# Attention regrouped: score, transpose and PV work of eight tiles placed anew on every engine

### Which function is being tuned?

```python
q = x_q @ W_q
kv = x_kv @ W_kv
k, v = (kv[..., :C], kv[..., C:])
...
attn = jnp.einsum('bhqd,bhkd->bhqk', q, k)
attn = attn + position_bias
attn = attn / SCALE
attn = jax.nn.softmax(attn, axis=-1)
y = jnp.einsum('bhqk,bhkd->bhqd', attn, v)
y = y.transpose(0, 2, 1, 3).reshape(B, Tq, C)
return y @ W_proj
...
x = x + jnp.tanh(g_xattn[0]) * _L0_xattn_ref(_layernorm(x, axis=-1), ctx_1024, ...)
x = x + jnp.tanh(g_ffn[0]) * _L0_ffn_ref(_layernorm(x, axis=-1), ...)
```

### What was edited?

In attention all engines get a new order for the eight tiles of a group. TensorE transposes seven or more tiles behind the scores and does the transposes by halves among the scores. PV of a group comes in two bursts of four key blocks. The PSUM copies are dealt by tile: eight halves of a group to ScalarE and eight to VectorE, by the two lists. The three PSUM banks of the transposes rotate without a break, for which the loop over heads has three heads in its body. At the edges, TensorE does 36 transposes before its first product; the scores of eight tiles (four before) are made among the last projections; the end of attention, the first loads and splits of the feed-forward layer and the last z2 transposes are placed anew. The functions of ScalarE, then VectorE, then TensorE:

```diff
+def by_threes(eng, n, body):
+
+    body(0)
+    body(1)
+    with eng.Fori(0, (n - 4) // 3) as i:
+        for k in range(3):
+            body(3 * i + (2 + k), (2 + k) % 3)
+    body(n - 2)
     body(n - 1)
...
-        LAG = 4
         NX = 8
         TILES = B * NQ
         ALL = H * TILES
-        PV0 = NQ + LAG + 1
-        KEYS_AT = ((), (0, 1), (), (2, 3), (), (4, 5), (), (6, 7))
+
+        ACT_COPIES = ((0, 0), (0, 1), (1, 0), (1, 1), (2, 1), (5, 0), (7, 0), (7, 1))
+        DVE_COPIES = ((2, 0), (3, 0), (3, 1), (4, 0), (4, 1), (5, 1), (6, 0), (6, 1))
...
-        def pT_bank(j, half):
-
-            return 4 + (2 * j + half) % 3
+        def pT_bank(h3, j, half):
+
+            return 4 + (2 * TILES * h3 + 2 * j + half) % 3
+
+        def outside(h, j):
+
+            return isinstance(h, int) and not 0 <= TILES * h + j < ALL
+
+        def half_tile(h, h3, j, half):
+
+            b, qt = j % TILES // NQ, j % NQ
+            return (probsT[:, b % 2, half * 4:half * 4 + 4, qt * P:(qt + 1) * P],
+                    bank[:, pT_bank(h3, j, half), :].rearrange("p (k q) -> p k q", q=P))
 
...
+            def heads(h, h3=None):
+                h3 = h % 3 if h3 is None else h3
+                for g in range(B):
+                    t = NQ * g
+                    for j in range(t - 9, t - 4):
+                        late_exponent(h, j)
+                    copy_half(h, h3, t - 11, 0)
+                    late_exponent(h, t - 4)
+                    take_output(h, g - 3)
+                    copy_half(h, h3, t - 9, 0)
+                    copy_half(h, h3, t - 9, 1)
+                    copy_half(h, h3, t - 8, 0)
+                    copy_half(h, h3, t - 8, 1)
+                    store_output(h, g - 3)
+                    copy_half(h, h3, t - 7, 0)
+                    copy_half(h, h3, t - 7, 1)
+                    late_exponent(h, t - 3)
+                    copy_half(h, h3, t - 6, 1)
+                    late_exponent(h, t - 2)
                     if is_last(h, H):
-                        if j % 8 == 2:
-                            ct = j // 8
-                            if ct == 0:
-                                act.wait_ge(wp_loaded, 16)
-                            copy(wp_hi[:, ct, :], wp_raw[:, ct, :]).then_inc(wp_hi_ready, 1)
-                        if j >= TILES - CT:
-                            ct = j - (TILES - CT)
-                            if ct == 0:
-                                act.wait_ge(y_loaded[0], 32)
-                            copy(y_hl[:, 0, 0, ct, :], y[:, 0, ct, :]).then_inc(y_hi_first, 1)
-
-            repeat(act, H, heads)
+                        split_wp(g)
+
+            by_threes(act, H, heads)
...
+                if isinstance(n, int):
+                    wait_count(dve, pT_ready, 2 * (n - NX + 1))
+                    dve.wait_ge(scores_ready, n + 1)
+                else:
+                    turned, scored = dve.to_reg(2 * (n - NX + 1)), dve.to_reg(n + 1)
+                    dve.wait_ge(scores_ready, 1)
+                    dve.wait_ge(pT_ready, turned)
+                    dve.wait_ge(scores_ready, scored)
...
+            def heads(h, h3=None, only=None):
+                h3 = h % 3 if h3 is None else h3
+                for g in range(B) if only is None else (only,):
+                    t = NQ * g
+                    seam = isinstance(h, int) and h == 0
+                    for j in range(t - 2, t + 1):
+                        if not (seam and j < NQ):
+                            add_bias(h, j)
+                    copy_half(h, h3, t - 6, 0)
+                    for j in range(t + 1, t + 3):
+                        if not (seam and j < NQ):
+                            add_bias(h, j)
+                    copy_half(h, h3, t - 5, 0)
+                    copy_half(h, h3, t - 5, 1)
+                    copy_half(h, h3, t - 4, 0)
+                    copy_half(h, h3, t - 4, 1)
+                    for j in range(t + 3, t + 5):
+                        if not (seam and j < NQ):
+                            add_bias(h, j)
+                    copy_half(h, h3, t - 3, 1)
+                    copy_half(h, h3, t - 2, 0)
+                    if not (seam and t + 5 < NQ):
+                        add_bias(h, t + 5)
+                    copy_half(h, h3, t - 2, 1)
+
+            by_threes(dve, H, heads)
...
+            def spin():
+
+                pe.wait_ge(ident_ready, 2)
+                for _ in range(36):
+                    pe.transpose(bank[:, 0, 0:P], ident[:, :], ident[:, :])
...
-            def bank_free(n, j, half):
-                u = 2 * j + half
-                before = u - 3 if u >= 3 else (63, 61, 62)[u] - 2 * TILES
-                tile = n - j + before // 2
-                if not (isinstance(tile, int) and tile < 0):
-                    pe.wait_ge(act_copied if before % 2 else dve_copied, tile + 1)
-
-            def transposes(n, j):
-                pe.wait_ge(normalised, n + 1)
-                for half in range(2):
-                    bank_free(n, j, half)
-                    for k in range(4):
-                        kt = 4 * half + k
-                        last = pe.transpose(bank[:, pT_bank(j, half), k * P:(k + 1) * P],
-                                            xs[:, j % NX, kt * P:(kt + 1) * P], ident[:, :])
-                    last.then_inc(pT_ready, 1)
-
-            def outputs(group, b, kt, h):
-                if kt == 0:
-                    pe.wait_ge(dve_copied, NQ * (group + 1))
-                    pe.wait_ge(act_copied, NQ * (group + 1))
-                    pe.wait_ge(v_loaded[b], 16 * (h + 1))
-                    wait_count(pe, y_taken, group)
-                for q in range(4):
-                    last = pe.matmul(bank[DH * q:DH * q + DH, Y_BANK, 0:QW], v_sb[:, b, kt, :],
-                                     probsT[:, b % 2, kt, q * QW:(q + 1) * QW],
-                                     start=(kt == 0), stop=(kt == NKT - 1))
-                if kt == NKT - 1:
-                    last.then_inc(pv_ready, 1)
-
-            def outputs_at(h, j):
-                back = j - PV0
-                h_of = h if back >= 0 else h - 1
-                b, at_ = (back % TILES) // NQ, back % NQ
-                for kt in KEYS_AT[at_]:
-                    outputs(B * h_of + b, b, kt, h_of)
-
-            def heads(h):
-                for j in range(TILES):
-                    n = TILES * h + j
-                    if isinstance(h, int) and n < LAG:
-                        continue
-                    if isinstance(h, int) and n == LAG:
-
-                        pe.wait_ge(dve_out, 2 * CT * NT)
-                    scores(n, j, h)
-                    if not (isinstance(h, int) and n < PV0):
-                        outputs_at(h, j)
-                    transposes(n - LAG, (j - LAG) % TILES)
-
-            repeat(pe, H, heads)
+            def bank_free(h, j, half):
+
+                j, half = j + (half - 3) // 2, (half - 3) % 2
+                if outside(h, j):
+                    return
+                group = NQ * (B * h + j // NQ)
+                if (j % NQ, half) in ACT_COPIES:
+                    pe.wait_ge(act_copied, group + ACT_COPIES.index((j % NQ, half)) + 1)
+                else:
+                    pe.wait_ge(dve_copied, group + DVE_COPIES.index((j % NQ, half)) + 1)
+
+            def turn(h, h3, j, half):
+                if outside(h, j):
+                    return
+                if isinstance(h, int) and TILES * h + j == 0 and half == 0:
+
+                    pe.wait_ge(dve_out, 2 * CT * NT)
+                if half == 0:
+                    pe.wait_ge(normalised, TILES * h + j + 1)
+                bank_free(h, j, half)
+                for k in range(4):
+                    kt = 4 * half + k
+                    last = pe.transpose(bank[:, pT_bank(h3, j, half), k * P:(k + 1) * P],
+                                        xs[:, j % NX, kt * P:(kt + 1) * P], ident[:, :])
+                last.then_inc(pT_ready, 1)
+
+            def outputs(h, b, keys):
+                if outside(h, NQ * b):
+                    return
+                group = B * h + b
+                for kt in keys:
+                    if kt == 0:
+                        pe.wait_ge(dve_copied, NQ * (group + 1))
+                        pe.wait_ge(act_copied, NQ * (group + 1))
+                        pe.wait_ge(v_loaded[b % B], 16 * (h + b // B + 1))
+                        wait_count(pe, y_taken, group)
+                    for q in range(4):
+                        last = pe.matmul(bank[DH * q:DH * q + DH, Y_BANK, 0:QW], v_sb[:, b % B, kt, :],
+                                         probsT[:, b % 2, kt, q * QW:(q + 1) * QW],
+                                         start=(kt == 0), stop=(kt == NKT - 1))
+                    if kt == NKT - 1:
+                        last.then_inc(pv_ready, 1)
+
+            def heads(h, h3=None, only=None):
+                h3 = h % 3 if h3 is None else h3
```

(192 more changed lines are left out.)

106 lines of the change are left out of this document (56 added, 50 removed).

### What did one profiled run look like?

One profiled execution on the slowest core, in us unless ns is written; L12 is line 12 of the kernel. 1 busy time (PEld: TensorE's weight loads), 2 busy tenths in 40 slices (PEclk: granted clock), 3 DMA queues, 4 the chain that ended last, 5 costly groups with the idle time before them and its releaser, 6 DMA issues.

```text
span 2129.7 us, 42445 instructions
## 1 busy us (share of the span) xinstructions
PE 2075.4 (97%) x14112; PEld 1605.0 (75%) x14112; DVE 1491.6 (70%) x2312; ACT 1188.3 (56%) x2083; POOL 929.3 (44%) x894
## 2 busy tenths in 40 slices
PE   8998999999999999999999999989999999999999
PEld 6886876767767776767767766878888887888887
DVE  6443459999999999999999995454556644556554
ACT  3222258888888898888889894322222221222222
POOL 1111227777777777777777775660101101011010
PEclk9999999999999999999999999999999999999999
DMA  8577366645555654555565434973434434344241
GB/s 285 208 249 248 131 220 185 167 121 137 156 161 147 177 159 120 140 158 157 154 175 158 115 101 158 318 300 99 156 109 146 158 100 145 111 146 162 98 132 60
DMA packets 163397, 342.03 MB, mean 161 GB/s; under 512 B 19442, under 2 KB 52210, under 8 KB 161266
## 3 DMA queue, kind: packets, MB, share of 16 engines
q1 hardware_dynamic: 115714, 265.39, 41.1%
q10 hardware_dynamic: 47600, 75.52, 10.0%
HBM read 265.34 MB, written 75.50 MB: 160 GB/s over the span
## 4 chain that ended last, share of the span: by engine, by line
PE 91%; issue 3%; DVE 2%; ACT 2%; DMA 1%; POOL 1%; ACTq 0%; DVEq 0%; SPq 0%; POOLq 0%
PE bank L1049 22%; PE bank L1163 16%; PE bank L1178 16%; PE bank L1060 12%; PE bank L979 11%; PE bank L967 9%; PE bank L1099 4%; DMA q_scr<-qk_out 1%; ACT xs L547 1%; PE bank L1126 1%; ACT probsT L513 1%; POOL z L486 1%; PE bank L1014 1%; PE bank L990 1%; DVE xs L784 0%
## 5 line engine op out<-in xcount | busy, mean ns | idle before, releaser
L784 DVE CUSTOM_DVE_ANT_0 xs<-bank,bias_sb 128x1024 f32<-128x1024 f32 x512 | 624.2, 1219 | 72.4 <-PE bank L979 72.4
L547 ACT ACTIVATE xs<-xs,exp_bias 128x1024 f32<-128x1024 f32 x512 | 588.7, 1150 | 110.5 <-DVE exp_bias L784 105.8
L454 POOL TENSOR_SCALAR xs<-xs,inv_sum 128x1024 f32<-128x1024 f32 x512 | 570.5, 1127 | 41.4 <-POOL inv_sum L450 38.2
L1049 PEld LDWEIGHTS bank<-ident,xs 128*128 128x128 f32 x4096 | 457.8, 141 | 164.1 <-POOL xs L454 84.8
L1049 PE MATMUL bank<-ident,xs 128*128 128x128 f32 x4096 | 546.1, 276 | 20.1 <-ACT probsT L513 15.7
L708 ACT ACTIVATE h_full<-bank,b_sb 128x512 f32<-128x512 f32 x128 | 88.2, 689 | 521.4 <-PE bank L1163 521.4
L979 PE MATMUL bank<-pack 128*128 128x512 f32 x1024 | 363.8, 436 | 2.4 <-DVE qk_out L774 2.4
L844 DVE COPY probsT<-bank 128x512 f32<-128x512 f32 x512 | 351.3, 686 | 20.5 <-PE bank L1049 20.4
L1163 PE MATMUL bank<-zT_u,w_hi 128*128 128x512 f32 x1024 | 317.3, 391 | 3.2 <-issue 3.0
L936 DVE TENSOR_TENSOR h_lo<-h_full,h_hi 128x512 fp32r<-128x512 f32 x128 | 95.9, 749 | 309.4 <-ACT h_hi L711 309.3
L513 ACT ACTIVATE probsT<-bank 128x512 f32<-128x512 f32 x512 | 297.2, 580 | 9.3 <-PE bank L1049 9.3
(11 more groups left out here) (99 smaller groups left out, 2190.2 us busy)
## 6 DMA issues: line engine op xcount, KB each, us to landing
bias_sb<-bias SPq DMA_DIRECT2D x128, 512.0 KB, 5.5
pack<-q_scr SPq DMA_DIRECT2D x128, 256.0 KB, 4.8
pack<-k_scr SPq DMA_DIRECT2D x128, 256.0 KB, 5.3
w_raw<-W1c SPq DMA_DIRECT2D x128, 256.0 KB, 2.7
w_raw<-W SPq DMA_DIRECT2D x128, 256.0 KB, 2.9
k_scr<-qk_out ACTq DMA_DIRECT2D x32, 512.0 KB, 3.5
q_scr<-qk_out ACTq DMA_DIRECT2D x32, 512.0 KB, 7.3
xin<-x SPq DMA_DIRECT2D x8, 1024.0 KB, 6.7
```

The lines of the kernel that those rows point to most:

```text
L454: pool.tensor_scalar(xs[:, k, :], xs[:, k, :], inv_sum[:, k:k + 1], 0.0, ALU.mult, ALU.add).then_inc(normalised, 1)
L547: act.activation(xs[:, i, :], xs[:, i, :], ACT.Exp, bias=exp_bias[:, i:i + 1], scale=-1.0, accum_out=row_sum[:, i:i + 1]).then_inc(exp_rea ...
L784: dve.tensor_tensor_reduce(out=xs[:, j % NX, :], in0=scores_bank(j), in1=bias_sb[:, qt, :], scale=-INV_SCALE, scalar=3.4e38, op0=ALU.add, ...
L1049: last = pe.transpose(bank[:, pT_bank(j, half), k * P:(k + 1) * P], xs[:, j % NX, kt * P:(kt + 1) * P], ident[:, :])
```

### How fast was the old version?

| what | value |
|---|---|
| time, median of 3 | 2132.41 us (2130.2 to 2134.21) |
| profiled execution, its own time | 2131.51 us |
| its span in the trace | 2129.7 us, mean granted clock 0.994 |
| PE busy over the span | 2075.4 us (97%) |
| DVE, ACT, POOL busy over the span | 1491.6, 1188.3, 929.3 us |
| PE on the chain that ended last | 91% |
| PE busy from 0 to 40 us | 31.61 us |
| PE busy from 290 to 310 us (projections to attention) | 17.11 us |
| PE busy from 1290 to 1310 us (attention to output projection) | 15.81 us |
| PE busy from 1390 to 1430 us (into the feed-forward layer) | 17.03 + 14.85 us |

### Did it help?

Slower: a run takes 3.3% more time than it did.

The changed kernel takes 2201.31 us (2196.18 to 2206.13), against 2131.3 us before on the same chip: a ratio of 1.0333, 95% interval 1.0319 to 1.0346, or 70 us slower. The profiled execution spans 2204.0 us at a mean granted clock of 0.987; PE is busy 2070.3 us (94%), DVE 1492.2, ACT 1175.9, POOL 921.7 us. The busy times are those of before within about 1%. What grew is idle time, in attention: the last scores are made at 1356.7 us of the span, before at 1289.1 us.

A forecast was written before the change was run, and what follows sets the result against it. TensorE was taken to set attention's pace at 1.95 us a tile. Savings of 38, 6, 5 and 4 us made 53 us; less 17 us for new waits, 36 us remained: 2096 us, from 2066 to 2130.

The forecast's parts named there:

- the allowance for new waits: In attention, 17 us taken off the 53 us gain because VectorE has hardly any slack for longer bursts, lag or clumped copies.
- The way to the other side: In attention, in-order lists make engines wait for each other 0.9 us a group, giving 2138 us; slower had chance 0.11.
- Fewer PV bursts save time on TensorE: In attention, PV bursts fall from 256 to 128, each costing about 0.3 us beyond its work: 38 us saved.
- a joined pair of scores: In attention, one pair of scores in each group stands together, worth about 0.1 us: 6 us over 64 groups.
- VectorE as the next limit: In attention, TensorE falls to about 1.85 us a tile, leaving VectorE's 1.79 us hardly any slack.
- The loop: In the loop over heads, turns and broken bank rotation come a third as often: 5 us or so saved.
- The edges: At attention's edges, where TensorE idles some 24 us in the table's stretches, the new order may give 4 us.

### Why was the prediction wrong?

The forecast was 2096 us and faster; the kernel took 2201.31 us, 3.3% slower than before.

**The main cause.** In each group of eight tiles the new ScalarE list puts the four DMA issues that store the previous output between two PSUM copies, at a point where ScalarE has only 0.5 us of work queued and TensorE needs the next copy. In the loop over heads the issues hold ScalarE's queue for 1.8 to 2.6 us, and TensorE then stands 0.9 to 1.7 us; a stall of this kind is in 56 of the 64 groups. With the same issues moved behind an exponential in the same queue the kernel took 2115.66 us, and with them on SyncE's queue 2111.27 us, against 2201.31 us: 86 and 90 us. A group fell from about 16.4 to 14.83 us. The Trainium skill (Perfetto Trace Analysis, "DMA Instruction — HWDGE (DVE, Sync)") says that the sequencer is free for its next instruction only after the descriptors have been generated, and that the time which the profiler reports for the instruction ends at that point. The trace agrees: the copy behind 2.35 us of issues started 0.10 us after their end. The Trainium skill (Perfetto Trace Analysis, "Sequencer Loop") has the sequencer push engine instructions into a queue. The trace of the kernel with the store moved agrees: its issues ran beside exponentials of 1.15 us, which kept following one another every 1.13 us.

**The step that failed** was the allowance for new waits: the prediction took off 17 us for VectorE's short slack and for copies in clumps, where the kernel had 86 to 90 us, on ScalarE's queue. The prediction compared engines by their busy time for each tile, and a DMA issue is in no busy time. ScalarE's 1.73 us a tile looked comfortable. What had to be read was its list, at the point where a store stands between two copies, together with the duration of the store's issues in the timeline of before, 0.80 us for each two of the four. The way to the other side that the prediction named, lists that make TensorE wait for copies by 0.9 us a group, is the kind of thing that happened, at 1.3 us on average (36 waits, 47.9 us, from 400 to 1100 us); what would cause it was not seen, and slower got a chance of 0.11.

**Fewer PV bursts save time on TensorE: right, and a little too high.** A burst had been priced at 0.3 us beyond its work, 38 us in all, and a joined pair of scores at 6 us more, 44 us. Without the stall a group takes 14.83 us where it took 15.33 us: 64 x 0.50 = 32 us, for bursts and the rest of TensorE's new order together. What was not said is that the saving depends on the other lists. With two bursts put into the order of before, alone, the kernel took 2220.66 us against 2128.85 us: VectorE, whose list alternates bias and copy, stood 1.1 us at each burst and came to set the pace.

**VectorE as the next limit: right as a limit, wrong as a cost.** With the stall and the long loop gone VectorE is busy 95.23 of 100 us, 1.79 us a tile as it had been, beside TensorE's 1.88 us. The two meet almost exactly, and TensorE's weight loads wait for VectorE's copies only 9.1 us in 700.

**The loop: wrong in sign.** A gain of 5 us was booked for turns and breaks of the bank rotation that come a third as often. The breaks alone were worth more than that: the kernel before waits 0.94 us at each head for a copy of ScalarE, one group in four takes 16.30 us in place of 15.33 us, and in the changed kernel that is gone, some 15 us in all. But the turns took more than this gave. Each turn of the three-head body cost 7 to 8 us over two groups, 24 us in all. At each, TensorE stood once for 4.3 to 4.7 us and once for some 2.8 us, and at the one looked at closely its granted clock then fell to 0.50, the 1.2 GHz level. With the stall gone and the body still long a turn cost 9 to 10 us. With one head in the body, and the transposes' banks restarted at each head, that kernel gained 17 us, from 2115.66 to 2098.72 us.

**The edges: the gain did not come.** 4 us of gain were booked. From the start of the first group's PV to the start of the sixty-second's, 61 groups later, the kernel before takes 1271.9 - 321.0 = 950.9 us and the changed one 1347.0 - 324.4 = 1022.6 us. All the rest, both edges and the other stages, takes 1178.8 us before and 1181.4 us after: 3 us more. Which of the changes at the edges gives or takes what was not tried, and the same rest differs by 5 us between two of the experiments with the same edges.

Put together, the forecast of 36 us saved missed by 105 us: about 70 us are new waits beyond the allowance, 15 us the loop, 12 us the bursts and 7 us the edges. These are estimates from the groups' times above.

The best of the experiments, at 2098.72 us, lies near the 2096 us forecast. That does not make the forecast sound: it reached that number for a kernel without two costs that this one has, the stall and the long body's turns.

### What carries over to other kernels?

When an engine's order is rewritten, list its DMA issues with its work: each occupies the queue for a time that the busy share leaves out. Here it was free with an exponential and more queued ahead of it, and dear between two short copies that another engine waited for. When two engines each seem to wait for the other, look at the queue rows of both between the two waits. Count an unrolled loop's turns in the trace before taking longer bodies for cheaper ones.

### What did the runs show of the hardware that was not expected?

Four DMA issues of the same size took 1.76 to 1.84 us in ScalarE's queue where SyncE issued no DMA meanwhile (15 groups of the changed kernel) and 2.07 to 2.59 us where it issued three or four (35 groups); no run varied this. A body of three heads made each loop turn cost 7 to 10 us, part of it at the clock's lower level (a group of 20.6 us, then one of 19.7 us, against 16.5 us), while a body of one head turned with no loss that the groups show, 15.2 us at a head's edge against 14.83 us.
